# Loads and a gather moved ahead of two stage changes, broadcast marks in the routing, and a reordered gather stage

**Profile.** One profiled execution on the slowest core, in us unless ns is written; L12 is line 12 of the kernel. 1 busy time (PEld: TensorE's weight loads), 2 busy tenths in 40 slices (PEclk: granted clock), 3 DMA queues, 4 the chain that ended last, 5 costly groups with the idle time before them and its releaser, 6 DMA issues. The chain is left out here.

```text
span 2397.3 us, 42950 instructions
## 1 busy us (share of the span) xinstructions
PE 2220.5 (93%) x13920; PEld 1913.9 (80%) x13920; DVE 1805.2 (75%) x3313; ACT 1565.5 (65%) x2815; POOL 468.3 (20%) x519
## 2 busy tenths in 40 slices
PE   8799999999998979999999999988889999996898
PEld 7688787787786759999999999986768777775676
DVE  6799999999997667767777777644448888884565
ACT  3399899898995316666666666643348888883343
POOL 1330120300001001100110010105023234333343
PEclk9899999999999979999999999998889999998898
DMA  7621222212124846656657757727554555545100
GB/s 279 213 79 35 71 73 57 70 40 66 44 61 138 281 155 241 238 196 243 246 188 248 250 186 243 245 84 236 212 158 122 137 128 140 126 100 186 58 18 18
DMA packets 228314, 354.30 MB, mean 148 GB/s; under 512 B 79095, under 2 KB 137100, under 8 KB 228158
## 3 DMA queue, kind: packets, MB, share of 16 engines
q1 hardware_dynamic: 211246, 310.97, 40.6%
q0 software_dynamic: 9232, 28.83, 3.7%
q10 hardware_dynamic: 7680, 12.59, 2.1%
HBM read 271.34 MB, written 76.62 MB: 145 GB/s over the span
## 5 line engine op out<-in xcount | busy, mean ns | idle before, releaser
L1030 DVE TENSOR_TENSOR a_pt_lo<-a_t,a_pt_hi 128x512 fp32r<-128x512 f32 x768 | 500.0, 685 | 65.5 <-ACT a_pt_hi L924 62.2
L924 ACT ACTIVATE a_pt_hi<-a_t 128x512 fp32r<-128x512 f32 x768 | 430.5, 598 | 99.0 <-PE a_t L841 49.5
L917 ACT ACTIVATE a_p<-a_s,a_nmax 128x1024 f32<-128x1024 f32 x384 | 429.2, 1118 | 43.3 <-DVE a_nmax L1022 33.5
L841 PE MATMUL a_t<-a_ident,a_p 128*128 128x128 f32 x3072 | 423.0, 276 | 16.7 <-DVE a_pt_lo L1030 15.9
L841 PEld LDWEIGHTS a_t<-a_ident,a_p 128*128 128x128 f32 x3072 | 354.1, 140 | 99.8 <-DVE a_pt_lo L1030 17.8
L1993 DVE TENSOR_TENSOR e_w_lo<-e_raw,e_w_hi 128x1024 fp32r<-128x1024 f32 x276 | 325.3, 1227 | 35.4 <-ACT e_w_hi L1888 34.5
L854 PE MATMUL a_o<-a_pt_hi,a_vz 128*128 128x512 f32 x768 | 336.9, 439 | 10.5 <-issue 8.9
L1022 DVE CUSTOM_DVE_ANT_0 a_s<-a_s,a_bias 128x1024 f32<-128x1024 f32 x256 | 313.2, 1224 | 4.6 <-PE a_s L830 3.4
L855 PE MATMUL a_o<-a_pt_lo,a_vz 128*128 128x512 f32 x768 | 302.1, 393 | 0.0
L1888 ACT ACTIVATE e_w_hi<-e_raw 128x1024 fp32r<-128x1024 f32 x276 | 276.2, 1085 | 27.1 <-DMA e_raw<-in_L_ffn_W_dram 13.6
L1778 PE MATMUL e_l<-e_h_hi,e_w_hi 128*128 128x256 f32 x1024 | 287.1, 280 | 0.0
(11 more groups left out here) (414 smaller groups left out, 4352.2 us busy)
## 6 DMA issues: line engine op xcount, KB each, us to landing
e_raw<-in_L_ffn_W_dram SPq DMA_DIRECT2D x276, 512.0 KB, 5.7
a_ks<-k1s SPq DMA_DIRECT2D x64, 256.0 KB, 4.0
a_ks<-k0s SPq DMA_DIRECT2D x192, 64.0 KB, 2.2
k1s<-r_k_hi SPq DMA_DIRECT2D x8, 1024.0 KB, 4.3
k1s<-r_k_lo SPq DMA_DIRECT2D x8, 1024.0 KB, 7.9
v1s<-g_v_st SPq DMA_DIRECT2D x8, 1024.0 KB, 5.7
a_qs<-q1s SPq DMA_DIRECT2D x64, 128.0 KB, 2.6
a_kl<-k1s SPq DMA_DIRECT2D x32, 256.0 KB, 4.6
```

What stands on the lines that cost most here:

```text
L841: ins = pe.transpose(t_ps[t % 2][:, u * P:(u + 1) * P], p[j % NP][:, u, t * P:(t + 1) * P], ident[:])
L917: act.activation(p[j % NP][:, t, :], s_ps[t % 2][:], ACT.Exp, bias=nmax[:, jb, t:t + 1], scale=-1.0, accum_out=sums[:, jb, t:t + 1]).then_ ...
L924: act.activation(pt_hi[t % NB4][:], t_ps[t % 2][:], ACT.Copy).then_inc(hi_moved.sem, 1)
L1030: dve.tensor_tensor(pt_lo[t % NB4][:], t_ps[t % 2][:], pt_hi[t % NB4][:].bitcast(F32), ALU.subtract).then_inc(lo_moved.sem, 1)
```

**Old kernel.**

| what | value |
|---|---|
| time, median of 3 | 2397.16 us (2396.99 to 2408.34) |
| the profiled execution: its time, its span | 2399.04 us, 2397.3 us |
| TensorE busy | 2220.5 us, 93% of the span |
| VectorE, ScalarE, GpSimd busy | 75%, 65%, 20% |
| last a0 operation, first of r | 749.57, 754.31 us |
| TensorE in g: wait for values copied out | 5.1 us in 2 waits |
| f: first load of outputs issued, first turn of rows | 2187.28, 2223.00 us |
| first zero product of e, of g, of f | 892.14, 1619.64, 2187.33 us |

**Reference program.**

```
x = x + tanh(g_xattn[0]) * attention0(layernorm(x), ctx, mask)      # 16 heads of 16
x = x + tanh(g_ffn[0]) * experts(layernorm(x))                      # top 2 of 8, mean of their outputs
x = x + tanh(g_xattn[1]) * attention1(x, ctx, null_kv)              # 8 heads of 64, one null key
x = x + tanh(g_ffn[1]) * gated(layernorm(x))                        # argmax over 256 gates, expert idx % 8
```

**Modification.**

- Routing: the 32 pairs of small comparisons become two broadcast comparisons for `at_high`, multiplied by the token numbers on GpSimd, and four for `at_low`. TensorE waits by eights. The zero products ahead of it go from 36 to 42.
- Experts: the six ring buffers and the buffer of the first rows are allocated ahead of the first attention (the routing's early loads land in the ring); the routing stage issues the first six weight chunks and the first gather. The zero products ahead of the first transposes go from 24 to 4.
- Gather: the same work in another order on TensorE, ScalarE and VectorE.
- Final: its weights and first outputs are loaded by the second attention's queue. The sum and the low part of later batches' outputs move from GpSimd to VectorE, and their high part to a later place on ScalarE. Zero products go from 44 and 32 to 12 and 24.

```diff
 # routing, GpSimd
             for b in range(1, B):
                 merge(b)
+            for k in range(TOP):
+                at = at_high[:, k * NB:(k + 1) * NB, :]
+                pool.wait_ge(split_at, k + 1)
+                pool.tensor_tensor(at, at.bitcast(F32), token[:].unsqueeze(2).broadcast_to([P, NB, SB]), ALU.mult
+                                   ).then_inc(token_at, 1)
+            pool.wait_ge(stored, 16 * (2 * B + 1))
+            pool.wait_ge(list_made, 1)
+            for i in range(TS):
+                pool.indirect_dma_start(LATER["first_rows"][:, i, :], None, xns,
+                                        bass.IndirectOffsetOnAxis(ap=list_i[:, i:i + 1], axis=0)
+                                        ).then_inc(LATER["first_loaded"], 16)
...
 # routing, SyncE
+            e0 = sync.value_load(tile_i[0:1, 0:1], min_val=0, max_val=E - 1)
+            for q in range(RING):
+                src = LATER["w1"][e0, q * P:(q + 1) * P, :] if q < KC else LATER["w2"][e0, (q - KC) * P:(q - KC + 1) * P, :]
+                sync.dma_start(LATER["raw"][q][:], src).then_inc(LATER["raw_loaded"][q], 16)
...
 # routing, TensorE
-            busy(pe, bank[0][:].rearrange("p a n -> p (a n)"), 36)
+            busy(pe, bank[0][:].rearrange("p a n -> p (a n)"), 42)
             for n in range(TOP * NB):
-                if n % 4 == 0:
-                    pe.wait_ge(marked, n // 4 + 1)
+                if n % NB == 0:
+                    pe.wait_ge(token_at, n // NB + 1)
+                if n % 8 == 0:
+                    pe.wait_ge(marked, n // 8 + 1)
...
 # routing, VectorE
-            for n in range(TOP * NB):
-                k, t = n // NB, n % NB
-                dve.tensor_scalar(at_low[:, n, :], iota_p[:], low_f[:, k, t:t + 1], None, ALU.is_equal)
-                ins = dve.tensor_scalar(at_high[:, n, :], iota_b[:], high_f[:, k, t:t + 1], token[:, t:t + 1],
-                                        ALU.is_equal, ALU.mult)
-                if n % 4 == 3:
-                    ins.then_inc(marked, 1)
+            for k in range(TOP):
+                dve.tensor_tensor(at_high[:, k * NB:(k + 1) * NB, :], iota_b[:].unsqueeze(1).broadcast_to([P, NB, SB]),
+                                  high_f[:, k, :].unsqueeze(2).broadcast_to([P, NB, SB]), ALU.is_equal
+                                  ).then_inc(split_at, 1)
+            flat_low = low_f[:].rearrange("p k t -> p (k t)")
+            for n in range(0, TOP * NB, 8):
+                dve.tensor_tensor(at_low[:, n:n + 8, :], iota_p[:].unsqueeze(1).broadcast_to([P, 8, P]),
+                                  flat_low[:, n:n + 8].unsqueeze(2).broadcast_to([P, 8, P]), ALU.is_equal
+                                  ).then_inc(marked, 1)
...
 # experts
-            gather(0)
...
-            for q in range(CH):
+            for q in range(RING, CH):
                 load_chunk(0, e0, q)
...
-            busy(pe, first_bank, 24)
+            busy(pe, first_bank, 4)
             turn_rows(0, 0)
...
 # gather, TensorE
-            values(3)
+            values(3, range(QT - 1))
             turn(1)
+            values(3, range(QT - 1, QT))
...
-            values(5)
+            values(5, range(QT - 1))
             turn(2)
+            values(5, range(QT - 1, QT))
...
 # gather, ScalarE
+            copy_values(0, range(2))
             act.wait_ge(loaded, 80)
...
-            copy_values(0)
+            copy_values(0, range(2, QT))
             context_high(1)
+            copy_values(1, range(2))
             norm.scalar(act, 0, eps[:], 1.0 + EPS)
-            copy_values(1)
+            copy_values(1, range(2, QT))
...
 # gather, VectorE
             residual(0)
+            statistics(0)
             normalise(0)
             rows_low(0)
             context_low(2)
+            queries_low(0)
             residual(1)
-            queries_low(0)
             context_low(3)
+            statistics(1)
             normalise(1)
...
 # final: the loads move into the attention's queue
+        def ahead(sync):
...
+            for piece, to in enumerate((ot0, ot20)):
+                sync.dma_start(to[:], o1s[0, piece].rearrange("(c p) t -> p c t", p=P)).then_inc(o_begun, 16)
+            load_w(0)
+            load_w(1)
...
+            load_w(2)
+            load_w(3)
+
+        attend(*LATER["a1"], ahead)
...
 # final, GpSimd
-            add(1)
             for b in range(B):
-                if b + 1 < B:
-                    low(b + 1)
-                total_of(b, 0)
-                if b + 2 < B:
-                    add(b + 2)
-                for s in range(1, QT):
+                for s in range(QT):
                     total_of(b, s)
...
 # final, TensorE
-            busy(pe, ex[3][:].rearrange("p a n -> p (a n)"), 44)
+            busy(pe, ex[3][:].rearrange("p a n -> p (a n)"), 12)
             project(0)
-            busy(pe, ex[3][:].rearrange("p a n -> p (a n)"), 32)
+            busy(pe, ex[3][:].rearrange("p a n -> p (a n)"), 24)
...
 # final, VectorE
+            def output_whole(b):
+                dve.wait_ge(o_loaded[b % 2], 32 * (b // 2 + 1))
+                dve.tensor_tensor(ot[b % 2][:], ot[b % 2][:], ot2[b % 2][:], ALU.add).then_inc(o_next, 1)
+
+            def output_low(b):
+                dve.wait_ge(o_hi_ready, OC + b)
+                dve.tensor_tensor(ot_lo[:], ot[b % 2][:], ot_hi[:].bitcast(F32), ALU.subtract).then_inc(o_ready, 1)
...
+            output_whole(1)
+            output_low(1)
...
+                if b + 2 < B:
+                    output_whole(b + 2)
                 accumulate(b, 3)
+                if b + 2 < B:
+                    output_low(b + 2)
                 merge(b, 2)
```

More of the change, by code:

```diff
@@ L1130, in stage_route @@
     pos, tile_i, list_i = kept("pos", [P, TOP, NB], I32), kept("tile_i", [P, J], I32), kept("list_i", [P, SB], I32)
+    ring = LATER["ring"] = ExitStack()
+    raw = LATER["raw"] = [ring.enter_context(nc.sbuf_tensor(f"raw{i}", [P, HID], F32)) for i in range(RING)]
+    LATER["first_rows"] = ring.enter_context(nc.sbuf_tensor("first_rows", [P, TS, D], F32))
+    LATER["raw_loaded"] = [nc.alloc_semaphore(f"raw_loaded{i}") for i in range(RING)]
+    LATER["first_loaded"], LATER["w1"], LATER["w2"] = nc.alloc_semaphore("first_loaded"), w1, w2
     with Space(nc, "r_first") as early:
-        w_raw, wk_raw = early.sb("w_raw", [P, KC, D]), early.sb("wk_raw", [P, KC, I1])
         bo_row, g_raw = early.sb("bo_row", [P, D]), early.sb("g_raw", [P, 1])
-        rows0, ot0, ot20 = early.sb("rows0", [P, QT, D]), early.sb("ot0", [P, KC, NT]), early.sb("ot2_0", [P, KC, NT])
+        rows0, ot0, ot20, wk_raw = (raw[i][:].rearrange("p (a n) -> p a n", a=a) for i, a in enumerate((QT, KC, KC, KC)))
+        w_raw = raw[4][:, 0:KC * D].rearrange("p (a n) -> p a n", a=KC)
         wo_loaded, wk_loaded, loaded = early.sem("wo_loaded"), early.sem("wk_loaded"), early.sem("loaded")
@@ L1223, in route @@
         tiles_made, stored, own = sp.sem("tiles_made"), sp.sem("stored"), sp.sem("own")
-        marked, listed = sp.sem("marked"), sp.sem("listed")
+        marked, listed, list_made = sp.sem("marked"), sp.sem("listed"), sp.sem("list_made")
+        split_at, token_at = sp.sem("split_at"), sp.sem("token_at")
         x1_ready = sp.sem("x1_ready")
@@ L1316, in _ @@
                     sync.dma_start(bias_s.rearrange("e p c -> p e c"), bcols[:]).then_inc(stored, 16)
+            sync.wait_ge(tiles_made, 1)
+            sync.wait_ge(o_ready, B)
+            sync.wait_ge(w_ready, KC)
+            sync.wait_ge(wk_ready, KC)
+            sync.wait_ge(u_full, UN * (2 * B - 2) + KC)
+            e0 = sync.value_load(tile_i[0:1, 0:1], min_val=0, max_val=E - 1)
+            for q in range(RING):
+                src = LATER["w1"][e0, q * P:(q + 1) * P, :] if q < KC else LATER["w2"][e0, (q - KC) * P:(q - KC + 1) * P, :]
+                sync.dma_start(LATER["raw"][q][:], src).then_inc(LATER["raw_loaded"][q], 16)
             sync.wait_ge(stored, 16 * (2 * B + 1))
@@ L1623, in stage_experts @@
     with Space(nc, "e") as sp:
-        RING = 6
         CH = 2 + HC + 2
@@ L1629, in stage_experts @@
         ROUNDS = HALVES
-        raw = [sp.sb(f"raw{i}", [P, HID]) for i in range(RING)]
+        raw, raw_loaded, rows_loaded = LATER["raw"], LATER["raw_loaded"], LATER["first_loaded"]
+        sp.sems += raw_loaded + [rows_loaded]
         w_hi, w_lo = sp.sb("w_hi", [P, CH, HID], F32R), sp.sb("w_lo", [P, CH, HID], F32R)
@@ L1634, in stage_experts @@
         b2_row, ones = sp.sb("b2_row", [2, HID], F32R), sp.sb("ones", [2, P], F32R)
-        rows = sp.sb("rows", [P, TS, D])
+        rows = LATER["first_rows"]
         x_hi, x_lo = sp.sb("x_hi", [P, KC, T], F32R), sp.sb("x_lo", [P, KC, T], F32R)
@@ L1650, in stage_experts @@
         made = sp.sem("made")
-        raw_loaded = [sp.sem(f"raw_loaded{i}") for i in range(RING)]
         split_hi, split = sp.sem("split_hi"), Count(sp.sem("split"), RING)
```

(77 more changed lines are left out.)

32 lines of the change are left out of this document (9 added, 23 removed).

**Forecast.** The prediction took single chains of small steps at three stage boundaries, where TensorE waits or multiplies zeros, as the bound. Routing 12, gather 5 and final 11 us sum to 28 us, from 2397 to 2369 us, range 2359 to 2383.

**After the run.** Change in run time: -1.7%.

The changed kernel takes 2357.46 us (median of 4 runs, 2355.51 to 2359.98) against 2397.07 us before: ratio 0.9829, 95% interval 0.9809 to 0.985, or 39.6 us less. Its profiled execution took 2358.34 us with a span of 2356.6 us, 40.7 us shorter than the span before.

What follows compares the result with a forecast made beforehand.

Steps and rivals of the forecast that it cites:

- The sum: Whole kernel: routing 12, gather stage 5 and final stage 11 us, together 28 us saved, from 2397 to 2369 us.
- gather at 5 us: Gather stage: a better order of the same work saves 5 us of TensorE's waits.
- final at 11: Final stage: early loads and a free GpSimd save about 8 and 4 us, less 1 us charged: 11 us net.
- routing at 12: Routing into experts: list about 5 us earlier, rows turned about 7 us after it instead of 13.7; 12 us in all.
- Better order should recover about half: Gather stage: about half of TensorE's waits for low parts and copied values returns, 5 us; the rest are single chains.
- the two named waits: Gather stage: TensorE waited 6.6 us for the queries' low parts and 5.1 us for values copied out.
- hide behind: Routing: GpSimd's two multiplications cost nothing beside VectorE's broadcast comparisons of about 7 us, so the list comes about 5 us earlier.
- the forecast 7: Start of the experts: rows turned about 7 us after the list instead of 13.7, with gather and weights loading early.
- about 8 us for the loads and 4 for the residual: Start of the final stage: loads done in the attention save about 8 us, GpSimd being free about 4 us.
- The charge of 1 us for the sums on VectorE: Final stage: VectorE's two added additions a batch, about 2.4 us, cost 1 us net because it waits elsewhere there.
- The feared loss of clock: Stage changes: fewer zero products keep the clock up less well; two or three us may return as slow matmuls.
- a slower ending near 2405: Expert and final matmuls: half clock for some 40 us costs 20 us, VectorE's sums 4 us in each of four batches.

**Why the forecast gain was too small.**

**The main cause.** The kernel gained 39.6 us because TensorE stands idle, or multiplies zeros, for less time where one stage hands over to the next and inside the gather stage. The largest share is the final stage. With that part alone the kernel ran at 0.9908 of its time, and the stage took 192.7 us instead of 210.0; with its loads issued by the attention the way to the first turn of rows fell from 35.7 to 22.5 us. Of that, 8.2 us are the first sum of outputs starting with the stage, and 4.3 us an operation of VectorE's residual that no longer waits behind one of GpSimd's. The gather stage's order alone gave 8.6 us in the trace and a ratio of 0.994. The routing and experts part alone gave 0.9942: 6.4 us to the first expert product and 4.5 to 6 us within the experts' stage, from matmuls that follow one another more closely, for a cause that stays open.

**Direction and places** were right: faster, around these three stage changes, with one stretch more that was not forecast. The sum was 28 us for a measured 39.6, and the lower end of the range, 2359, lies 1.5 us above the measured 2357.5. The step that failed is the sizing of the terms: gather at 5 us was 8.6 to 11.8, final at 11 was 16.8, the inside of the experts' stage at nothing was 6.0, and routing at 12 was 7.4. The shortfall in routing took off part of the excess in the others.

**Gather, forecast 5 us: the term mis-sized most among those named.** "Better order should recover about half" was a guess without a row behind it, and half of the 11.7 us would have been 5.9. The order alone measured 8.6 us, and the stretch in the whole change was 11.8 shorter. With the order alone 9.3 of the 11.7 us in the two named waits went. I had also left out a third wait of the same kind in the same list, for the low parts of transposes, 4.0 us before and 1.6 with the order alone. The 3.2 us between 8.6 and 11.8 are shorter waits for normalised rows (3.0 against 4.0 us), at the entry to the second attention (6.3 against 7.4) and for its first keys (none against 1.2), at the same granted clock of 0.85. Kernels with this stage untouched differed by up to 5 us, so they may not be the change's.

**Routing, forecast 12 us, measured 7.** Too large in both halves. The list came 2.9 us earlier, not 5: two of the four broadcast comparisons took 2.28 us, against 1.21 for the other two, while GpSimd multiplied the high marks. I had written that those multiplications "hide behind" VectorE's work; they slowed it by about 2 us. The forecast also left out TensorE: 24 of its 32 products for the list ran in one piece of 5.31 us behind the second comparison, and the list waited 3.1 us for them after the last comparison, where it had waited 1.1. The Trainium skill, in "SBUF — State Buffer", section "Who interferes with whom", says that a VectorE instruction with two SBUF inputs contends with a GpSimd instruction that reads SBUF; both are of that kind here, and the trace agrees with 2.28 against 1.21 us, each ending 1.08 us after GpSimd's operation. Then the step from the list to the turned rows took 9.4 us instead of the forecast 7. The gather, now issued ahead of the stage change, holds GpSimd until 3.4 us after the list and pushes the change out by 2 us (7.5 instead of 5.5 from the list to the next stage's first matmul). What had held the turn was the row of 24 zero products: cutting it to 4 alone, with every load as late as before, shortened the way from the list to the first expert product from 17.3 to 14.2 us, and the whole change brought 13.4. The early loads, which looked like the heart of this part, are worth 0.8 us of it, net of those 2 us.

**Experts, forecast nothing, measured 6.0 us.** The sum had no term for it. With the ring and the rows' buffer merely allocated ahead of the attention and nothing loaded early, the stretch was 708.9 us instead of 715.7, so the early loads aren't the cause. The expert products started 116.4 ns apart before and 115.4 ns after. With the buffers in their old places the mean ran from 115.7 to 116.7 ns, with the new places from 115.2 to 115.4: the two go together, but the gap between the groups is smaller than the spread within one, so it is not shown that the place is the cause. A thing that touches every one of 5,000 matmuls by 1 ns weighs as much as a stage change.

**Final, forecast 11 us, measured 16.8.** The forecast of about 8 us for the loads and 4 for the residual was right in size (8.2 and 4.3). The credit for the 4 was not: I gave it to GpSimd being freed, but with the sums left on GpSimd and only the loads early the residual also took 1.67 us, since GpSimd's sum was over before. The 4.3 us are in part luck: the residual took 5.95 us because one of its operations, 0.48 us by itself, took 4.76 us behind GpSimd's sum, and one kernel with this stage untouched met no such wait and had its first turn after 32.7 us instead of 35.7. The charge of 1 us for the sums on VectorE had the wrong sign. After the first turn the stage was 3.5 us shorter, 4.1 with the final part alone, about as much as the 3.2 us that TensorE had waited there for the accumulators and that fell to 0.3. With the loads early and the sums left on GpSimd that wait was 10.2 us.

**The feared loss of clock did not come with the whole change.** I had set 2 to 3 us aside, and a slower ending near 2405, for fewer zero products. From the first turn in the final stage to its end the granted clock was 0.89 before and 0.88 after, and in the experts 1.00 in both. In the 20 us around the experts' start it was 0.71 before and 0.79 after, though 20 zeros were gone: real products simply began sooner. With the zeros cut alone, where nothing took their place, it was 0.62, and the first expert product still came 2.9 us earlier, though the 20 us behind it passed 133 matmuls instead of 147, which costs some 1.7 us.

**What to carry to other kernels.**

Before pricing early loads, ask what else stands ahead of the first use: a row of filler matmuls sized for the old latency hides the gain until it is cut, and may be the whole gain. When engines meet at a stage change, work put just ahead of it on any engine delays all of them. When a reorder removes a wait of one kind, add up all waits of that kind in the stage's list, and take the full sum as the upper bound rather than half of it. Where a VectorE operation with two inputs in SBUF can start behind a long GpSimd operation, count the wait until that one ends, and look for runs where the meeting does not happen.

**What the runs showed of the hardware.**

A saturated stream of matmuls with 256 columns ran at two distances from start to start, near 113 and near 118 ns, at a granted clock of 0.99 to 1.00 over the stretch, in groups of some tens. The share near 118 ns was 46% to 82% in eight kernels with the same expert products, and the means were 115.2 to 116.7 ns. The three lowest belong to the three kernels with the buffers moved. The next, 115.7 ns, belongs to the kernel in which only 20 zero products were taken out. What decides between the two distances stays open.

A VectorE operation with two inputs in SBUF that started while a GpSimd operation was reading SBUF ended only after it, in the places shown here: 4.76 us instead of 0.48 for 256 elements a partition, 4.48 instead of 0.16 for 4 elements, 2.28 instead of 1.21 for 1,024, ending 0.3, 0.0 and 1.1 us behind GpSimd's. The price was not a factor but what was left of GpSimd's operation.

TensorE's clock falls at different moments in executions of the same code: the gather stage's untouched stretch had a granted clock of 0.86 to 0.89 and took 146.2 to 151.2 us. A gain of 4 us in such a stage is read from its waits, not from its length.
